# A graph layer on eight cores: two gathered tiles are dealt anew over the DMA engines' lanes and fetched ahead of two others

## The chip, the cores and the metric

The kernel runs on the 8 cores of one Trainium2 chip. Each core has five engines with queues of their own: PE (TensorE, matmuls), DVE (VectorE), ACT (ScalarE), POOL (GpSimd) and SP (SyncE), and 16 DMA engines, called lanes below. No core talks to another. The metric is the device time of the slowest core in microseconds, as the median of several executions; less is better.

## What is computed

The reference is one layer of a graph network over 4096 nodes with 256 features. `x` is 4096x256, `adj` a 4096x4096 matrix of zeros and ones whose low numbered nodes have many edges, all in float32.

```python
h = jnp.maximum(_layernorm(x, axis=-1), 0.0)
A = adj + jnp.eye(N, dtype=adj.dtype)
deg = A.sum(axis=1)
dinv = jnp.where(deg > 0, jax.lax.rsqrt(deg), 0.0)
A = A * dinv[:, None] * dinv[None, :]
R = h[:SIZE_U] @ weightr
D = h[SIZE_U:] @ weightd
out = A @ jnp.concatenate([R, D], axis=0) + bias
return x + jax.nn.leaky_relu(out, negative_slope=0.01)
```

## The kernel before, in words

**Tiles.** A core owns 512 nodes and computes their rows of the output. The 3584 other nodes are 28 tiles of 128 (`OTHERS`), one node to a partition. The host hands over the columns of `adj` between all nodes and the own ones (`adjT`, 8 MB). For the weight of a neighbour the core needs the neighbour's degree, so the sum over its whole row of `adj` (16 KB), and its row of `x`. A node without an edge to the core's own nodes is not needed.

**Gathers.** SP loads `adjT` first. `find_needed` (lines 356 to 363) takes the maximum over each node's columns on DVE and writes into `fetch` the node's row number, or a number beyond the bound where it isn't needed. POOL then issues one indirect DMA per tile in the order 0 to 27 (lines 235 to 255), which leaves out rows beyond the bound. A tile's 128 partitions belong to the lanes in eights (`engine_of`: lane 8*(p//64) + (p//4)%8); the host deals the nodes over the lanes, but which of them are needed is chance. Tiles 0 to 23 bring `x` and `adj` rows (17 KB) from `table`; tiles 24 to 27 (`DIRECT`) only `adj` rows, as their `x` is loaded beforehand; tile 27 comes in three parts (`LAST_PARTS`). There are six buffers (`RING`): the issue for tile t waits until DVE (`dve_taken`) and ACT (`act_summed`) are through with tile t - 6.

**Each tile.** ACT sums 2176 of the 4096 columns (`sum_tile`, line 267), DVE the others (line 368). DVE also takes mean and variance (`bn_stats`, line 382) and writes the rectified row to `g` (`rectify`, line 374), of which there are eight (`BUFS`): `rectify(t)` waits for PE to have added tile t - 8. For groups of tiles (`GROUPS`) DVE makes degrees (`take_degrees`, lines 397 to 392), ACT the square root (line 280), DVE the scales `c` (lines 407 to 410), and ACT scales `g` (line 288). PE adds the tile: `add_tile` (line 600) takes two matmuls of 512 columns; a float32 matmul shows as two passes in the timeline, so a tile is x4.

**In between.** PE's queue holds other work at fixed places of the tile loop (lines 681 to 693): the own rows (`add_own`, line 622), the transposes of the direct tiles' features (`turn_direct`, line 647, first behind tile 4) and their product with the weights (`weigh_direct`, line 657), for which ACT copies results (lines 296 and 300), and `weigh_first` behind tile 15, the product of the first half's sum with the weights. DVE takes that sum from PE with `take_z(0)` behind its tile 16 (line 522).

**The end.** Tiles 24 to 27 need only a scale of their own: sum, root, scale (`scale_direct`, line 458), then `add_direct` on PE (line 666), four matmuls of 256 columns. `weigh_second` (line 626) weighs the second half's sum, for which DVE takes the sum with `take_z(1)`. PE's queue ends with `add_direct(0)`, `weigh_second`, `add_direct(1)`, `(2)` and `(3)`. The results go through ACT, DVE and SP out.

All queues are in order; nothing but the code's order and the semaphores decides when something runs.

## Time and profile before

| what | us |
|---|---|
| median of three runs (lowest, highest) | 160.74 (159.42, 161.15) |
| the profiled execution | 159.44 |
| its span on the slowest core, core 2 | 157.6 |
| spans of the eight cores | 154.1 to 157.6 |
| PE busy, of 157.6 | 108.3 |
| DVE busy | 109.2 |
| ACT busy | 86.5 |

The span goes from a core's first to its last instruction; the execution's time has 1.84 us around it. Of the chain of work that ended last, followed back from the last instruction, 47% are transfers, 21% ACT, 15% PE and 7% DVE. Times in a timeline are counted from the span's start. A row of it has start, duration, engine, line, operation, result and operands, shape, and a count of merged instructions; in brackets how long the engine was idle before and who ended that. Busy time alone says little here, since each stage is held up by something else: what matters is who waits for whom in which stretch.

### The profile page before, as it was taken

The page shows a single profiled execution, that of the slowest core. Times are in us where ns is not written, and L with a number is a line of the kernel's source. Part 1 is how long each engine was busy: PE and PEld are TensorE (multiplying, and loading weights), DVE is VectorE, ACT ScalarE, POOL GpSimd, SP SyncE. Part 2 cuts the span into 40 slices and gives each one's busy share as a digit, 9 for nine tenths or more (in the row PEclk, how much of TensorE's full clock was granted, in tenths as well). Part 3 has the DMA queues.
Part 4 walks back from the last instruction along what each step waited for, and adds up shares of the span by engine and source line. Part 5 has one row for each costly group of instructions (what it writes and reads, how often), then busy time and mean ns, then how long its engine had stood idle before and what let it go on. Part 6 is the DMA issues. An engine that isn't in the chain of part 4 may idle for free.

```text
span 157.6 us, 1229 instructions; the slowest of 8 cores (154.1 to 157.6 us)
## 1 busy us (share of the span) xinstructions
PE 108.3 (69%) x290; PEld 47.3 (30%) x290; DVE 109.2 (69%) x329; ACT 86.5 (55%) x118; POOL 46.1 (29%) x44
## 2 busy tenths in 40 slices
PE   0002999999924000499298899979999996599660
PEld 0000111112104000244043456635464441258440
DVE  0599697793896284999830759743898955698763
ACT  8993000000578263995805969693296775644740
POOL 8992000572116222207230223301224381000000
PEclk9999999999997555569969999999999999999999
DMA  4999999999999999987999999999999999962003
GB/s 116 247 289 314 326 310 345 333 357 310 329 345 345 331 309 327 349 314 271 345 309 309 311 360 314 331 327 336 349 323 337 337 313 310 335 260 87 12 0 133
DMA packets 6137, 45.74 MB, mean 290 GB/s; under 512 B 2236, under 2 KB 2237, under 8 KB 3063
## 3 DMA queue, kind: packets, MB, share of 16 engines
q0 software_dynamic: 4256, 35.18, 66.3%
q1 hardware_dynamic: 1874, 10.49, 21.2%
q14 instruction: 5, 0.04, 0.1%
q8 instruction: 2, 0.03, 0.1%
HBM read 71.83 MB, written 0.52 MB: 459 GB/s over the span
## 4 chain that ended last, share of the span: by engine, by line
DMA 47%; ACT 21%; PE 15%; DVE 7%; issue 4%; SPq 2%; POOL 1%; POOLq 0%; DVEq 0%
DMA slots<-table,fetch 19%; ACT slots L267 15%; DMA adjT<-columns 15%; DMA slots<-last,fetch 12%; PE z_ps L600 10%; ACT g L288 4%; PE z_ps L622 3%; SPq L208 1%; PE list_ps L657 1%; DVE own_rows L582 1%; DVE own_rows L585 1%; ACT relu_turned L296 1%; DVE z_sb L522 1%; POOL slots L248 1%; ACT root L280 1%
## 5 line engine op out<-in xcount | busy, mean ns | idle before, releaser
L267 ACT ACTIVATE slots<-slots 128x2176 f32<-128x2176 f32 (+4 forms) x30 | 55.4, 1846 | 41.0 <-DMA slots<-table,fetch 38.9
L600 PE MATMUL z_ps<-adjT,g 128*128 128x512 f32 x96 | 46.2, 626 | 22.1 <-ACT g L288 22.1
L244 POOL DMA_INDIRECT slots<-table,fetch x24 | 26.2, 1092 | 74.7 <-ACT slots L267 38.3
L591 PE MATMUL deg_ps<-adjT,ones 128*1 128x512 f32 x64 | 29.3, 619 | 15.0 <-DMA adjT<-columns 15.0
L368 DVE SCALAR_TENSOR_TENSOR slots<-slots 128x960 f32<-128x960 f32 (+4 forms) x30 | 33.1, 1106 | 0.8 <-DMA slots<-direct_rows,fetch 0.8
L600 PEld LDWEIGHTS z_ps<-adjT,g 128*128 128x128 f32 x96 | 18.4, 199 | 44.1 <-ACT g L288 24.6
L382 DVE BATCH_NORM_STATS2 stats<-slots 128x6 f32<-128x256 f32 x24 | 10.1, 422 | 12.5 <-DMA slots<-table,fetch 12.5
L359 DVE TENSOR_REDUCE most<-adjT 128x4 f32<-128x2048 f32 x7 | 16.0, 2281 | 2.5 <-DMA adjT<-columns 2.5
L591 PEld LDWEIGHTS deg_ps<-adjT,ones 128*1 128x1 f32 x64 | 5.5, 86 | 37.8 <-issue 37.8
L288 ACT ACTIVATE g<-g,c 128x256 f32<-128x256 f32 x24 | 10.8, 497 | 3.7 <-DVE c L410 3.7
L262 ACT ACTIVATE slots<-ones 128x4352 f32<-128x4352 f32 x3 | 11.2, 3812 | 0.0
L232 POOL MEMSET slots<- 128x4352 f32 x3 | 11.0, 3715 | 0.0
L407 DVE TENSOR_TENSOR square<-root 128x2 f32<-128x2 f32 (+1 forms) x10 | 1.6, 162 | 11.6 <-ACT root L280 11.6
L374 DVE TENSOR_SCALAR g<-slots,meanvar 128x256 f32<-128x256 f32 x24 | 8.5, 353 | 0.9
L280 ACT ACTIVATE root<-inverse 128x2 f32<-128x2 f32 (+2 forms) x14 | 2.8, 197 | 11.2 <-DVE inverse L392 7.4
L622 PE MATMUL z_ps<-adjT,own_rows 128*128 128x512 f32 x16 | 8.7, 669 | 0.0
L248 POOL DMA_INDIRECT slots<-direct_rows,fetch x3 | 4.1, 1357 | 7.8 <-ACT slots L267 7.1
L488 DVE TENSOR_SCALAR own_rows<-xs,meanvar 128x256 f32<-128x256 f32 x4 | 6.2, 1616 | 0.0
L666 PE MATMUL y_ps<-direct,adjT 128*128 128x256 f32 x16 | 4.3, 393 | 2.3 <-DVE direct L458 2.3
L522 DVE TENSOR_TENSOR z_sb<-z_ps,dinv_row 128x512 f32<-128x512 f32 x4 | 2.6, 685 | 4.6 <-PE z_ps L600 4.6
L267 ACT ACTIVATION_READ_ACCUMULATOR slots<-slots 128x1 f32 x30 | 5.6, 188 | 0.0
L486 DVE TENSOR_SCALAR own_in<-meanvar 128x4 f32<-128x4 f32 x1 | 5.4, 5393 | 0.0
(82 smaller groups left out, 104.0 us busy)
## 6 DMA issues: line engine op xcount, KB each, us to landing
adjT<-columns SPq DMA_DIRECT2D x7, 1024.0 KB, 19.3
adjT<-own_columns SPq DMA_DIRECT2D x1, 1024.0 KB, 9.7
xs<-x_own SPq DMA_DIRECT2D x1, 512.0 KB, 4.9
direct<-x_direct SPq DMA_DIRECT2D x1, 512.0 KB, 6.8
w_sb<-weights SPq DMA_DIRECT2D x1, 512.0 KB
out<-own_rows SPq DMA_DIRECT2D x2, 256.0 KB, 2.1
slots<-table,fetch POOLq DMA_INDIRECT x24, 18.9
slots<-direct_rows,fetch POOLq DMA_INDIRECT x3, 19.5
```

The source lines that it names most:

```text
L232: nc.gpsimd.memset(slots[:, s, :], 0.0).then_inc(slot_cleared[s], 1)
L244: nc.gpsimd.indirect_dma_start(out=slots[:, t % RING, :], out_offset=None, in_=table[:, :], in_offset=at, bounds_check=DIRECT[0] * P - 1, ...
L262: nc.scalar.activation(slots[:, s, :], ones[:, 0:1].broadcast_to([P, ROW]), ACT.Copy, scale=0.0).then_inc(slot_cleared[s], 1)
L267: nc.scalar.activation(cols, cols, ACT.Copy, accum_out=total).then_inc(act_summed, 1)
L288: nc.scalar.activation(g[:, t % BUFS, :], g[:, t % BUFS, :], ACT.Copy, scale=c[:, t:t + 1]).then_inc(g_ready, 1)
L359: step(nc.vector.tensor_reduce(most[:, s], adjT[:, s, :], AX_X, ALU.max, apply_absolute_value=True))
L368: return mark(nc.vector.scalar_tensor_tensor(out=left, in0=left, scalar=0.0, in1=right, op0=ALU.add, op1=ALU.add, accum_out=total))
L374: return nc.vector.tensor_scalar(g[:, t % BUFS, :], x_rows(t), meanvar[:, t, 0:1], 0.0, ALU.subtract, ALU.max)
L382: read = mark(nc.vector.bn_stats(stats[:, t, :], x_rows(t)))
L591: ins = pe.matmul(colsum_ps, ones[:, 0:1], adjT[:, t, :], start=(first and t == t0), stop=(last and t == t1 - 1))
L600: ins = pe.matmul(z_ps[:, half, k, :], g[:, t % BUFS, k * P:(k + 1) * P], adjT[:, t, :], start=first, stop=last)
L622: pe.matmul(z_ps[:, o // OWN_HALF, k, :], g_own[:, o, k * P:(k + 1) * P], adjT[:, OTHERS + o, :], start=False, stop=False)
```

## The change

Tiles 24 and 25 (`ROUTED`) are no longer gathered with each node in its own partition. The core counts for each lane the rows that all the other tiles need there, and then gives the needed rows of tile 24 to the lanes with the fewest, up to eight a lane, and those of tile 25 on top of that. DVE makes the counts (`count_rows`, `rank_needed` behind tile 12), PE compares them by matmuls against small constant tables (`compare_levels`, `rank_nodes`), and DVE turns the result into a permutation (`make_route`, `lane_map`) and row numbers for the gather. POOL's order is now 0 to 21, 24, 25, 22, 23, 26, 27 (`ORDER`), and ACT and DVE sum the tiles in that order. The sums of the two tiles come out in permuted partitions; PE brings them back with `lane_map` (`return_sums`, behind tile 21), and DVE makes their degrees (`take_returned`, ahead of its tile 23) and scales (`scale_routed`). `add_direct(0)` and `add_direct(1)` both stand ahead of `weigh_second` now. POOL makes the constant tables at the start, DVE finishes them in `make_route_tables` ahead of tile 0.

```diff
+ROUTED = DIRECT[:2]
+ORDER = tuple(range(ROUTED[0] - 2)) + ROUTED + tuple(range(ROUTED[0] - 2, ROUTED[0])) + DIRECT[2:]
+NEEDS_AFTER = 12
+FIRST_ROUTE_AFTER = 13
+SECOND_ROUTE_AFTER = 15
+RANKS_AFTER = 5
+SECOND_LEVELS_AFTER = 7
...
-            for t in range(OTHERS):
-                pool.wait_ge(fetch_ready, t + 1)
+            for n, t in enumerate(ORDER):
+                if t in ROUTED:
+                    pool.wait_ge(route_ready, ROUTED.index(t) + 1)
+                else:
+                    pool.wait_ge(fetch_ready, t + 1)
...
+            def count_rows(n):
+                rows = rows_here[:, n:n + 1]
+                nc.vector.tensor_scalar(rows_wide[:], ones[:, 0:ENGINES], rows, None, ALU.mult)
+                nc.vector.tensor_scalar(rows_by_engine[:], id_row[:, 0:ENGINES], engine_col[:], rows, ALU.is_equal,
+                                        ALU.mult).then_inc(rows_counted, 1)
+
+            def rank_needed():
+                dve.wait_ge(dinv_row_made, 1)
+                step(nc.vector.tensor_scalar(most[:], picked[:], 0.0, None, ALU.is_lt))
+                rows = rows_here[:, 0:1]
+                step(nc.vector.tensor_reduce(rows, most[:, 0:ROUTED[0]], AX_X, ALU.add))
+                step(nc.vector.scalar_tensor_tensor(out=rows, in0=most[:, LAST - 1:LAST], scalar=rows,
+                                                    in1=most[:, LAST:], op0=ALU.add, op1=ALU.add))
+                count_rows(0)
+                for n, t in enumerate(ROUTED):
+                    nc.vector.tensor_scalar(dinv_diag[:, 2 + n, :], ranking[:], most[:, t:t + 1], None,
+                                            ALU.mult).then_inc(ranking_ready, 1)
+
+            def make_route(n):
+                t = ROUTED[n]
+                dve.wait_ge(ranks_made, 1)
+                dve.wait_ge(levels_made, n + 1)
+                step(nc.vector.tensor_scalar(lower[:], levels(n), float(LANES), float(2 * LANES), ALU.max, ALU.min))
+                step(nc.vector.tensor_reduce(place[:, n:n + 1], lower[:], AX_X, ALU.add))
+                step(nc.vector.tensor_scalar(lane_map(n), ranks[:, n * P:(n + 1) * P], place[:, n:n + 1], None,
+                                             ALU.is_equal))
+                step(nc.vector.tensor_tensor(dinv_diag[:, 2 + n, :], lane_map(n), id_row[:], ALU.mult))
+                step(nc.vector.tensor_reduce(source[:, n:n + 1], dinv_diag[:, 2 + n, :], AX_X, ALU.add))
+                nc.vector.tensor_scalar(fetch[:, t:t + 1], source[:, n:n + 1], float(NONE + n * P), None,
+                                        ALU.add).then_inc(route_ready, 1)
+                if n == 0:
+                    step(nc.vector.scalar_tensor_tensor(out=rows_here[:, 1:2], in0=source[:, 0:1], scalar=0.0,
+                                                        in1=rows_here[:, 0:1], op0=ALU.is_lt, op1=ALU.add))
+                    count_rows(1)
+
+            def take_returned():
+                s = slice(ROUTED[0], ROUTED[-1] + 1)
+                dve.wait_ge(returned, 1)
+                step(nc.vector.tensor_scalar(degree[:, s], routed_degrees, 1.0, None, ALU.add))
+                invert_degrees(s)
...
             for t in range(DIRECT[0]):
+                if t == ROUTED[0] - 2:
+                    for n in range(len(ROUTED)):
+                        sum_routed(ROUTED[n])
                 take_tile(t)
+                if t == ROUTED[0] - 2:
+                    take_returned()
...
+                if t == NEEDS_AFTER:
+                    rank_needed()
+                if t == FIRST_ROUTE_AFTER:
+                    make_route(0)
+                if t == SECOND_ROUTE_AFTER:
+                    make_route(1)
...
+            def rank_nodes():
+                pe.wait_ge(ranking_ready, len(ROUTED))
+                pe.matmul(ranks, ones[:], dinv_diag[:, 2:2 + len(ROUTED), :].rearrange("p n q -> p (n q)"),
+                          start=True, stop=True).then_inc(ranks_made, 1)
+
+            def compare_levels(n):
+                pe.wait_ge(rows_counted, n + 1)
+                pe.matmul(levels(n), same_engine[:], rows_wide[:], start=True, stop=False)
+                pe.matmul(levels(n), ones[:], rows_by_engine[:], start=False, stop=False)
+                pe.matmul(levels(n), ident[:], tie_order[:], start=False, stop=True).then_inc(levels_made, 1)
+
+            def return_sums():
+                pe.wait_ge(act_summed, turn(ROUTED[-1]) + 1)
+                pe.wait_ge(routed_summed, len(ROUTED))
+                pe.wait_ge(relu_turned_ready, len(DIRECT))
+                for n, t in enumerate(ROUTED):
+                    pe.matmul(routed_degrees[:, n:n + 1], lane_map(n), sum_dve[:, t:t + 1], start=True, stop=False)
+                    ins = pe.matmul(routed_degrees[:, n:n + 1], lane_map(n), sum_act[:, t:t + 1], start=False,
+                                    stop=True)
+                ins.then_inc(returned, 1)
...
                 add_tile(t)
                 if t == SPREAD_AFTER:
                     spread_dinv()
+                if t == ROUTED[0] - 3:
+                    return_sums()
+                if t == RANKS_AFTER:
+                    compare_levels(0)
+                    rank_nodes()
+                if t == SECOND_LEVELS_AFTER:
+                    compare_levels(1)
...
             add_direct(0)
+            add_direct(1)
             weigh_second()
-            for n in range(1, len(DIRECT)):
+            for n in range(2, len(DIRECT)):
                 add_direct(n)
```

On PE, this is the stretch from the first turn (`deg_ps` from `direct`) over tiles 5 and 6 (`z_ps` from `g`) to the own rows and the first weighing, in the kernel before:

```order
L647 MATMUL deg_ps<-ident,direct 128x128 [waits direct_relu]
L647 MATMUL deg_ps<-ident,direct 128x128
L600 MATMUL z_ps<-adjT,g 128x512 [waits g_ready]
L600 MATMUL z_ps<-adjT,g 128x512
L600 MATMUL z_ps<-adjT,g 128x512 [waits g_ready]
L600 MATMUL z_ps<-adjT,g 128x512
L622 MATMUL z_ps<-adjT,own_rows 128x512 [waits own_ready]
L622 MATMUL z_ps<-adjT,own_rows 128x512
L657 MATMUL list_ps<-w_sb,relu_turned 128x256 [waits relu_turned_ready,consts_in]
```

The same stretch of PE's queue with the change:

```order
L805 MATMUL deg_ps<-ident,direct 128x128 [waits direct_relu]
L805 MATMUL deg_ps<-ident,direct 128x128
L737 MATMUL z_ps<-adjT,g 128x512 [waits g_ready]
L737 MATMUL z_ps<-adjT,g 128x512
L763 MATMUL y_ps<-rows_wide,same_engine 128x16 [waits rows_counted]
L764 MATMUL y_ps<-rows_by_engine,ones 128x16
L765 MATMUL y_ps<-tie_order,ident 128x16
L758 MATMUL y_ps<-dinv_diag,ones 128x256 [waits ranking_ready]
L737 MATMUL z_ps<-adjT,g 128x512 [waits g_ready]
L737 MATMUL z_ps<-adjT,g 128x512
L780 MATMUL z_ps<-adjT,own_rows 128x512 [waits own_ready]
L780 MATMUL z_ps<-adjT,own_rows 128x512
```

Between tiles 5 and 6 now stand three matmuls that wait for DVE's counts and one that waits for DVE's ranking. A group of the same three stands between tiles 7 and 8, behind the second turn; on PE with the change:

```order
L805 MATMUL deg_ps<-ident,direct 128x128 [waits direct_relu]
L805 MATMUL deg_ps<-ident,direct 128x128
L737 MATMUL z_ps<-adjT,g 128x512 [waits g_ready]
L737 MATMUL z_ps<-adjT,g 128x512
L763 MATMUL y_ps<-rows_wide,same_engine 128x16 [waits rows_counted]
L764 MATMUL y_ps<-rows_by_engine,ones 128x16
L765 MATMUL y_ps<-tie_order,ident 128x16
L737 MATMUL z_ps<-adjT,g 128x512 [waits g_ready]
L737 MATMUL z_ps<-adjT,g 128x512
```

Before, tile 8 followed tile 7 with nothing between. On DVE, tile 22 (`bn_stats` with `got4`) is followed by tile 23 (`got5`) in the kernel before:

```order
L382 BN_STATS stats<-slots 128x6 [waits got4]
L368 SCALAR_TENSOR_TENSOR slots,sum_dve<-slots 128x960
L385 BN_AGGR meanvar<-stats 128x2 [waits dve_step]
L374 TENSOR_SCALAR g<-slots,meanvar 128x256 [waits tile_added,dve_step]
L382 BN_STATS stats<-slots 128x6 [waits got5]
L368 SCALAR_TENSOR_TENSOR slots,sum_dve<-slots 128x960
L385 BN_AGGR meanvar<-stats 128x2 [waits dve_step]
L374 TENSOR_SCALAR g<-slots,meanvar 128x256 [waits tile_added,dve_step]
```

With the change, on DVE, where tiles 24 and 25 have the buffers 4 and 5 and tiles 22 and 23 the buffers 0 and 1:

```order
L433 SCALAR_TENSOR_TENSOR slots,sum_dve<-slots 128x1280 [waits got4]
L433 SCALAR_TENSOR_TENSOR slots,sum_dve<-slots 128x1280 [waits got5]
L450 BN_STATS stats<-slots 128x6 [waits got0]
L433 SCALAR_TENSOR_TENSOR slots,sum_dve<-slots 128x960
L453 BN_AGGR meanvar<-stats 128x2 [waits dve_step]
L442 TENSOR_SCALAR g<-slots,meanvar 128x256 [waits tile_added,dve_step]
L592 TENSOR_SCALAR degree<-deg_ps 128x2 [waits returned]
L457 SCALAR_TENSOR_TENSOR product<-degree,spread 128x2 [waits dve_step]
L459 RECIPROCAL inverse<-product 128x2 [waits dve_step]
L460 SCALAR_TENSOR_TENSOR inverse<-degree,inverse 128x2 [waits dve_step]
L450 BN_STATS stats<-slots 128x6 [waits got1]
L433 SCALAR_TENSOR_TENSOR slots,sum_dve<-slots 128x960
```

The two routed tiles' sums stand ahead of tile 22, and between tiles 22 and 23 DVE waits for `returned`, which PE gives behind tile 21.

## Rows read from the trace of the kernel before

**Rows 1.** The page's throughput of core 2 in 40 equal slices of its span.

```profile
GB/s 116 247 289 314 326 310 345 333 357 310 329 345 345 331 309 327 349 314 271 345 309 309 311 360 314 331 327 336 349 323 337 337 313 310 335 260 87 12 0 133
```

**Rows 2.** Timeline of ACT, core 2: the sum of the last part.

```profile
148.06 0.51 ACT L267 ACTIVATE slots<-slots 128x384 f32<-128x384 f32 x1
```

**Rows 3.** Timeline of PE, core 2, from its small matmuls to tile 21.

```profile
48.91 1.79 PE L610 MATMUL deg_ps<-ones,deg_row 1*128 1x1 f32 x8 [4.68 <-ACT deg_row L316]
...
83.71 0.61 PE L647 MATMUL deg_ps<-ident,direct 128*128 128x128 f32 x4
...
87.19 1.98 PE L600 MATMUL z_ps<-adjT,g 128*128 128x512 f32 x4 [1.15 <-ACT g L288]
...
91.59 0.61 PE L647 MATMUL deg_ps<-ident,direct 128*128 128x128 f32 x4
92.03 3.60 PE L600 MATMUL z_ps<-adjT,g 128*128 128x512 f32 x8
...
127.32 5.31 PE L600 MATMUL z_ps<-adjT,g 128*128 128x512 f32 x12
```

**Rows 4.** Timeline of PE, core 6: the first turn, and tiles 19 to 21.

```profile
84.89 0.61 PE L647 MATMUL deg_ps<-ident,direct 128*128 128x128 f32 x4
...
128.49 5.31 PE L600 MATMUL z_ps<-adjT,g 128*128 128x512 f32 x12
```

**Rows 5.** PE's waits from 86 to 133 us, core 2: total, times, longest.

```profile
PE z_ps L600 <- ACT g L288: 1.1, 1, 1.1
PE list_ps L657 <- ACT relu_turned L296: 0.8, 1, 0.8
```

**Rows 6.** Timeline of DVE, core 2: scales, then tiles 12, 13 and 14.

```profile
87.66 0.16 DVE L407 TENSOR_TENSOR square<-root 128x2 f32<-128x2 f32 x1 [7.61 <-ACT root L280]
...
88.12 0.42 DVE L382 BATCH_NORM_STATS2 stats<-slots 128x6 f32<-128x256 f32 x1
...
90.74 0.42 DVE L382 BATCH_NORM_STATS2 stats<-slots 128x6 f32<-128x256 f32 x1
...
95.20 0.42 DVE L382 BATCH_NORM_STATS2 stats<-slots 128x6 f32<-128x256 f32 x1
```

**Rows 7.** Timeline of PE, core 2, behind tile 21: first instruction of each step.

```profile
135.76 3.70 PE L600 MATMUL z_ps<-adjT,g 128*128 128x512 f32 x8 [3.14 <-ACT g L288]
139.63 1.10 PE L666 MATMUL y_ps<-direct,adjT 128*128 128x256 f32 x4 [0.16 <-DVE direct L458]
...
141.55 1.13 PE L626 MATMUL y_ps<-w_sb,z_sb 128*128 128x256 f32 x4
...
145.10 1.03 PE L666 MATMUL y_ps<-direct,adjT 128*128 128x256 f32 x4
...
151.11 1.10 PE L666 MATMUL y_ps<-direct,adjT 128*128 128x256 f32 x4 [0.62 <-DVE direct L458]
```

**Rows 8.** One line's view, DVE on 128x128: ns least/median/most, first and last start.

```profile
L507 DVE TENSOR_SCALAR dinv_diag<-ident,dinv_own x4: 281/284/324, 65.9 to 66.5; 128x128 f32<-128x128 f32 x4
```

**Rows 9.** DVE's waits from 76 to 133 us, core 2: take_z(0).

```profile
DVE z_sb L522 <- PE z_ps L600: 4.6, 1, 4.6
```

**Rows 10.** Timeline of DVE, core 2: tile 23.

```profile
131.46 0.43 DVE L382 BATCH_NORM_STATS2 stats<-slots 128x6 f32<-128x256 f32 x1 [2.65 <-DMA slots<-table,fetch]
```

**Rows 11.** The chain that ended last, core 2 (start, us, what): tile 27's first part.

```profile
126.19 19.64 DMA slots<-last,fetch
```

**Rows 12.** Timelines of PE behind waits: cores 0, 5 and 4, in this order.

```profile
134.59 5.14 PE L600 MATMUL z_ps<-adjT,g 128*128 128x512 f32 x8 [4.52 <-ACT g L288]
...
76.42 3.46 PE L600 MATMUL z_ps<-adjT,g 128*128 128x512 f32 x4 [3.08 <-ACT g L288]
...
76.49 1.98 PE L600 MATMUL z_ps<-adjT,g 128*128 128x512 f32 x4 [3.08 <-ACT g L288]
```

**Rows 13.** Stretch of core 0: length, busy PE, PEld, DVE, ACT, POOL, granted clock, DMA share, GB/s.

```profile
134.00:138.00 4.00, 3.41 (x5) 1.63 (x6) 2.67 (x10) 2.58 (x5) 0.00 (x0) 0.57 0.94 326
```

**Rows 14.** Timeline of POOL, core 2: the issue of tile 25, the 26th.

```profile
119.64 0.99 POOL L248 DMA_INDIRECT slots<-direct_rows,fetch  x1 [0.73 <-issue]
```

More of the change, by code:

```diff
@@ L105, in build_program @@
         warm = sb("warm", [P, 1])
+        same_engine = sb("same_engine", [P, P])
+        ranking = sb("ranking", [P, P])
+        id_row = sb("id_row", [P, P])
+        tie_order = sb("tie_order", [P, ENGINES])
+        engine_col = sb("engine_col", [P, 1])
+        order_col = sb("order_col", [P, 1])
+        rows_here = sb("rows_here", [P, 2])
+        rows_wide = sb("rows_wide", [P, ENGINES])
+        rows_by_engine = sb("rows_by_engine", [P, ENGINES])
+        lower = sb("lower", [P, ENGINES])
+        place = sb("place", [P, len(ROUTED)])
+        source = sb("source", [P, len(ROUTED)])
         most = sb("most", [P, OTHERS])
@@ L144, in build_program @@
         consts_in = sem("consts_in")
+        route_consts = sem("route_consts")
+        ranking_ready = sem("ranking_ready")
+        ranks_made = sem("ranks_made")
+        rows_counted = sem("rows_counted")
+        levels_made = sem("levels_made")
+        route_ready = sem("route_ready")
+        routed_summed = sem("routed_summed")
+        returned = sem("returned")
         got = [sem(f"got{s}") for s in range(RING)]
@@ L183, in build_program, with turn, slot @@
         out_done = sem("out_done")
+        def turn(t):
+            return ORDER.index(t)
+        def slot(t):
+            return turn(t) % RING
         def x_rows(t):
-            return slots[:, t % RING, 0:C]
+            return slots[:, slot(t), 0:C]
         def columns(t, a, b):
-            return slots[:, t % RING, C + a:C + b]
+            return slots[:, slot(t), C + a:C + b]
         def arrived(t):
-            return 16 * (t // RING + 1)
+            return 16 * (turn(t) // RING + 1)
         def y_block(b):
@@ L197, in build_program, with levels, lane_map @@
         turned_block = deg_ps[:, 0:C]
+        engine_row, order_row = dinv_diag[:, 0, :], dinv_diag[:, 1, :]
+        ranks = y_ps[:, 1, 0:len(ROUTED) * P]
+        routed_degrees = deg_ps[:, 0:len(ROUTED)]
+        def levels(n):
+            return y_ps[:, 0, n * ENGINES:(n + 1) * ENGINES]
+        def lane_map(n):
+            return dinv_diag[:, n, :]
         weighed_block = list_ps[:, 0:C]
@@ L397, in take_degrees @@
                 nc.vector.tensor_scalar(spread[:, s], meanvar[:, s, 1], EPS, None, ALU.add)
-                dve.wait_ge(act_summed, t1)
+                dve.wait_ge(act_summed, turn(t1 - 1) + 1)
                 dve.wait_ge(dve_step, steps[0])
@@ L558, in _ @@
                     scale_columns(DIRECT[t - SCALE_COLUMNS_AT])
-            for n in range(2):
-                sum_direct(DIRECT[n])
-                if n == 1:
-                    take_z(1)
-                add_direct_sums(DIRECT[n])
-                invert_direct(DIRECT[n])
-                scale_direct(n)
+            scale_routed()
+            take_z(1)
             sum_direct(DIRECT[2])
```

91 lines of the change are left out of this document (65 added, 26 removed).

## Prediction, made before the changed kernel ran

> **What bounds the kernel now.** I read the throughput of the DMA engines by slice first, then what waits for the last transfers, then the timelines and waits of PE and DVE from 76 us on. The first view says that the gathers run at 310 to 350 GB/s, at 335 in the slice before 138 us, and then fade: 260, 87 and 12 GB/s in the three slices from 138 us [rows 1]. A few lanes still work while the others are done. ACT sums the last third of tile 27 at 148.06 us [rows 2], 9.5 us before the end at 157.6. So on core 2 the last few microseconds hang on uneven lanes.
>
> The timelines say something else about the 50 us before that. On core 2 PE ends the first turn of `direct` at 83.71 + 0.61 = 84.32 us and the matmuls of tile 21 at 127.32 + 5.31 = 132.63 us [rows 3]: 48.3 us. On core 6 it is 84.89 + 0.61 = 85.50 and 128.49 + 5.31 = 133.80 us [rows 4]: 48.3 us again, though the cores have other transfers. Between 86 and 133 us PE waits for only 1.1 + 0.8 us in all [rows 5]. So in this stretch PE is full, and whatever makes it wait there comes out at tile 21 unshortened. That is the part to look at, since two of the three new PE steps are put into its first ten microseconds and the third at its end.
>
> **What the change does to the lanes.** Counting from the inputs the needed rows per lane (a partition's lane by `engine_of`), the fullest lane of core 2 has 142 rows and the mean is 127.7. Filling tiles 24 and 25 into the emptiest lanes leaves 132. No byte is added. Left at 138 us on core 2 are 260 + 87 + 12 GB/s for slices of 3.94 us (157.6 / 40), 1414 KB, or 4.2 us at 335 GB/s [rows 1], so the gathers could end at 142.2 us; the fullest lane's 4.3 rows of 16.4 KB above the mean, at a sixteenth of 335 GB/s, make 145.6 the other bound. The gain of this alone is 2 to 6 us.
>
> **First wait.** `compare_levels(0)` stands on PE behind tile 5 and waits for `rows_counted`, which DVE gives behind tile 12. PE is through with tile 5 at 87.19 - 1.15 = 86.04 us [rows 3]. DVE cannot be earlier than now: it stands at `square` until 87.66 us for a root from ACT (7.61 us idle), and begins tile 13 at 90.74 us [rows 6]. There `rank_needed` now begins. Its three dependent steps cost 0.2 us each (the three small operations from 87.66 to the next at 88.12 us [rows 6]), the two of `count_rows` 0.25, so the counts are there at 91.6. PE waits 5.6 us. Then three level matmuls of two passes: a turn of four passes with 128 columns takes 92.03 - 91.59 = 0.44 us to the next instruction [rows 3], so six passes 0.66; at the pace of eight one-column passes in 1.79 us [rows 3] it would be 1.34. I take 0.66, the nearer shape. The ranking matmul has 256 columns in two passes, 2 x 0.22 (sixteen such passes go from 141.55 to 145.10 [rows 7]). Tile 6 begins at 91.6 + 0.05 + 0.66 + 0.44 = 92.75 instead of 87.19: **5.6 us late**. Queued behind it are tile 6, the own rows, `weigh_direct(0)` and `turn_direct(1)`, for which ACT waits, and for ACT's root DVE.
>
> **Second wait.** `turn_direct(1)` ends at 91.59 + 0.61 = 92.20 us, now 97.8. From its end to DVE's tile 14 at 95.20 us [rows 3, 6] are 3.0 us (ACT copies, sums tile 13, takes the root; DVE makes scales). So `make_route(0)` begins at 100.8. Two steps of 0.2, three of 128x128 at 0.28 [rows 8] plus 0.05, 0.08 for `fetch`, 0.2 and 0.25: counts for the second level at 102.7. PE ends tile 7 half of 3.60 us after 92.03, so 93.83 before and 99.4 now; it waits 3.3 us, takes 0.66, and begins tile 8 at 103.4 instead of 93.83: **9.6 us late** in all. `make_route(1)` (1.6 us) hides in the 4.6 us in which DVE waits for PE before `take_z(0)` [rows 9]; without that cover it would cost its 1.6 us.
>
> **Third wait.** `return_sums` stands behind tile 21, and `take_returned` on DVE ahead of tile 23. Tile 21 ends at 142.2 on core 2. Eight one-column passes cost 0.9 (at 0.11) to 1.79 us [rows 3]; I take 0.9 and 0.2 for the result. DVE's four steps are 0.8. Only then, at 144.1, DVE takes tile 23, though it is in (131.46 us now [rows 10], 141.1 with the 9.6). From there to tile 22's matmuls it takes 135.76 - 131.46 = 4.3 us [rows 7, 10]. So PE goes on 6.2 us after tile 21, where it is 3.1 now.
>
> **The end.** After that PE has everything at once: tiles 22 and 23 with 139.63 - 135.76 = 3.87 us, two direct tiles at 141.55 - 139.63 = 1.92, `weigh_second` 145.10 - 141.55 = 3.55, one more direct tile 1.92; 13.2 in all. Then the last direct tile begins, which stands 157.6 - 151.11 = 6.5 us ahead of the end [rows 7]. In sum 6.2 + 13.2 + 6.5 = 25.9 us behind tile 21. Core 6 is last at tile 21: 133.80 + 9.6 + 25.9 = **169.3 us**. The gathers don't bind any more: the last tile's first issue at 126.19 takes 19.64 us to its landing [rows 11]; 9.6 later it lands at 155.4 us even so, and core 2's last direct tile begins at 142.2 + 6.2 + 13.2 = 161.6.
>
> **The clock.** Where PE waited long, its next matmuls ran slower: after 4.52 us tiles 22 and 23 took 5.14 us on core 0 [rows 12] against 3.70 [rows 7], and the granted clock of that stretch is 0.57, so mostly the lower level of 1.2 GHz [rows 13]. After 3.08 us one tile took 3.46 on core 5 and 1.98 on core 4 [rows 12]. So a wait of over 4 us costs some 1.45 us, one of 3 us that or nothing. Three waits of 5.6, 3.3 and 5.1 us (6.2 less the passes): 1.45 + 0.75 + 1.45 = **3.7 us**. The Trainium skill (TensorE: Matmul & The Clock Gate, "Why this matters for your kernels") asks for no long idle gaps between bursts of matmuls, as the array falls back to half rate. By that rule each of the three waits pays, 4.4 us by core 0's row; core 4's row shows a wait that didn't.
>
> **Sum.** 169.3 + 3.7 = 173.0 us of span. The profiled execution took 159.44 us with a span of 157.6, so 1.84 lies around it: **174.8 us**. (It stands 1.3 under the median of the three runs, 160.74.) With no clock loss it is 171.1; with 1.34 for each level step, 1.79 for the return and three full clock losses 178.
>
> **Rivals.**
> - *Only the first wait costs* (the second count is there when PE comes): 133.80 + 5.6 + 25.9 + 2.9 of clock + 1.84 = 170.0. Against it: ACT's sum of 2 us lies between the turn and DVE's root whatever happens.
> - *The gathers come late too.* Issues wait for DVE and ACT, so the slots are freed up to 9.6 us later. Tile 23 has the issue that stands at 119.64 [rows 14]; at 129.2, with the 19.64 us of [rows 11], it lands at 148.9, 4.8 us after DVE wants it at 144.1: 179.6. Against it: 19.64 us is the time of a full queue, and the queue would be short.
> - *No wait in mid-kernel*, only the third: 133.80 + 25.9 + 1.45 + 1.84 = 163.0. It needs DVE past tile 12 before PE is past tile 5, and [rows 3, 6] have it 4.7 us behind.
> - *Faster: the landing decides.* If PE and DVE keep up, the end is 9.5 us behind the last landing: 142.2 to 145.6 + 9.5 + 1.84 = 153.5 to 156.9, middle 155.2. It decides only where tile 21 plus 25.9 us comes before that, so with tile 21 done by 129.2 us; core 6 has it at 133.80 with no delay at all. The Trainium skill (DMA: Bandwidth & Descriptors, "Specifications") gives a core some 358 GB/s of HBM; by this the even drain would take 3.9 us, not 4.2, as an estimate.
>
> **Chances.** The sum as worked out 0.60, first wait only 0.10, late gathers 0.14, third wait only 0.09, landing 0.07. The forecast is 174.8 us. Its own bounds are 171.1 to 178; the range goes from 168, which takes in the first rival, to 180, which takes in late gathers, and leaves out the last two cases. One per cent, 1.6 us, is about what a measurement tells from no change: faster 0.07, same 0.04 (the lower part of the fourth case), slower 0.89.
>
> **What would show it.** PE idle some 5.6 us ahead of its first level matmul and 3.3 ahead of the next group, both ended by DVE; tile 21 ending 48.3 + 9.6 us behind the first turn; DVE idle ahead of `degree` from `deg_ps`, and PE idle 5 us ahead of tile 22; a chain that ends over PE, not DMA; lanes whose last pieces land close together, well before the end. Wrong if PE's idle time between tiles 5 and 21 stays near 2 us, or if tile 21 ends near 134 us.

## The result, and the profile after

| | before | changed |
|---|---|---|
| median of ten runs each, us | 160.06 | 178.12 |
| lowest and highest, us | 158.34 to 161.15 | 176.60 to 179.07 |
| profiled execution, us | 159.44 | 177.22 |
| its span on the slowest core, us | 157.6 (core 2) | 175.5 (core 7) |

The changed kernel is slower: the ratio is 1.1157, with a 95% interval from 1.1105 to 1.1209. The prediction was 174.8 us with a range of 168 to 180. Some executions of an eight-core program are disturbed; the ratios leave them out and the medians don't, so that the two can differ by some tenths of a per cent.

The page of the changed kernel, core 7: busy tenths of PE, granted clock and throughput in 40 slices of 4.39 us, and the chain that ended last.

```profile
PE   0006999999240009939429938999999998099990
PEclk9999999999855555999955795799999999957997
GB/s 125 261 303 317 323 340 340 338 325 331 318 333 333 330 298 347 198 314 325 298 311 311 226 20 226 270 151 306 189 213 289 306 308 308 331 250 6 0 0 120
PE 42%; DMA 31%; ACT 13%; DVE 6%; issue 3%; SPq 2%; POOLq 0%
```

Two things stand out against [rows 1]. The gathers fade out within two slices, with 331, 250 and 6 GB/s, and the slice with 6 begins 17.5 us ahead of the end: they no longer bind, and the chain runs over PE with 42% where it was 15%. And in mid-kernel the throughput falls to 20 GB/s in the slice from 100.9 us. The clock is at 5 to 7 tenths in the slices around it and once more near the end.

The timeline of PE on core 7, from the first turn to tile 8, and from tiles 19 to 21 to the last direct tile:

```profile
82.91 0.61 PE L805 MATMUL deg_ps<-ident,direct 128*128 128x128 f32 x4
83.35 1.88 PE L737 MATMUL z_ps<-adjT,g 128*128 128x512 f32 x4
91.20 0.61 PE L763 MATMUL y_ps<-rows_wide,same_engine 128*128 128x16 f32 x2 [5.97 <-DVE rows_by_engine L557]
...
92.51 1.20 PE L758 MATMUL y_ps<-dinv_diag,ones 128*128 128x256 f32 x2
93.50 3.62 PE L737 MATMUL z_ps<-adjT,g 128*128 128x512 f32 x4
...
100.21 0.61 PE L805 MATMUL deg_ps<-ident,direct 128*128 128x128 f32 x4
100.66 1.88 PE L737 MATMUL z_ps<-adjT,g 128*128 128x512 f32 x4
106.02 0.61 PE L763 MATMUL y_ps<-rows_wide,same_engine 128*128 128x16 f32 x2 [3.48 <-DVE rows_by_engine L557]
...
107.33 3.76 PE L737 MATMUL z_ps<-adjT,g 128*128 128x512 f32 x4
...
142.61 5.31 PE L737 MATMUL z_ps<-adjT,g 128*128 128x512 f32 x12
147.76 0.28 PE L772 MATMUL deg_ps<-sum_dve,dinv_diag 128*128 128x1 f32 x2
...
153.93 6.59 PE L737 MATMUL z_ps<-adjT,g 128*128 128x512 f32 x8 [5.23 <-ACT g L352]
...
169.00 1.03 PE L824 MATMUL y_ps<-direct,adjT 128*128 128x256 f32 x4
```

These rows answer to [rows 3, 4, 7]. All three waits are there: 5.97 us ahead of the first level matmul, 3.48 ahead of the second group, both ended by DVE's counts, and 5.23 ahead of tile 22. What follows each is slow: tile 6 takes 3.62 us and tile 8 3.76 (1.98 and half of 3.60 in [rows 3]), tiles 22 and 23 take 6.59 (3.70 in [rows 7]). From the end of the first turn, 83.52 us, to the end of tile 21, 147.92, it is 64.4 us instead of 48.3. The other cores show the same three waits within 0.4 us, but not the same slow matmuls: on cores 2, 5 and 7 this stretch takes 64.3 to 64.6 us, on the five others 61.6 to 62.0. On core 0, tiles 6 and 8:

```profile
94.99 2.91 PE L737 MATMUL z_ps<-adjT,g 128*128 128x512 f32 x4
...
106.81 3.31 PE L737 MATMUL z_ps<-adjT,g 128*128 128x512 f32 x4
```

Stretches of core 7 (length, then busy time of PE, PEld, DVE, ACT and POOL with instruction counts, granted clock, DMA share, GB/s):

```profile
91.00:100.00 9.00, 8.80 (x20) 5.09 (x21) 2.38 (x9) 0.00 (x0) 0.12 (x1) 0.59 0.85 289
100.00:106.00 6.00, 2.54 (x10) 1.21 (x8) 2.36 (x13) 5.52 (x9) 0.99 (x1) 0.93 0.08 35
106.00:111.00 5.00, 4.98 (x11) 2.91 (x12) 4.29 (x15) 0.13 (x1) 0.99 (x1) 0.50 0.78 265
154.00:161.00 7.00, 7.00 (x11) 3.21 (x12) 1.58 (x4) 3.20 (x5) 0.00 (x0) 0.59 0.32 133
```

A granted clock of 0.50 is the lower level of 1.2 GHz for the whole stretch; behind each wait the array was mostly there. From 91 to 100 us ACT does nothing at all. Its timeline says why: it stands in the queue for PE's first weighing, which is behind tile 6.

```profile
100.41 0.37 ACT L364 COPY direct<-list_ps 128x256 f32<-128x256 f32 x1 [10.79 <-PE list_ps L815]
```

While ACT waits 10.79 us it frees no buffer, POOL has none to issue into, and the gathers run dry: a DMA share of 0.08 from 100 to 106 us.

### The profile page after: what moved, and what is told of

Read it like the earlier page. It is cut to its first block, busy times and chain, and to the rows that moved or that the text cites. A ratio compares the mean times of both kernels' runs of the same rounds, so it can differ in the third digit from the quotient of the medians.

```text
span 175.5 us, 1301 instructions; the slowest of 8 cores (170.6 to 175.5 us)
## 1 busy us (share of the span) xinstructions
PE 119.3 (68%) x312; PEld 54.7 (31%) x312; DVE 114.4 (65%) x350; ACT 86.3 (49%) x117; POOL 47.9 (27%) x50
## 4 chain that ended last, share of the span: by engine, by line
PE 42%; DMA 31%; ACT 13%; DVE 6%; issue 3%; SPq 2%; POOLq 0%
PE z_ps L737 23%; DMA slots<-table,fetch 18%; DMA adjT<-columns 13%; ACT slots L331 9%; PE z_ps L780 4%; ACT g L352 2%; PE z_ps L784 2%; PE y_ps L784 2%; PE list_ps L815 2%; PE y_ps L824 2%; SPq L255 2%; PE z_ps L824 1%; DVE own_rows L719 1%; ACT relu_turned L360 1%; DVE own_rows L722 1%
## 5 line engine op out<-in xcount | busy, mean ns | idle before, releaser
L737 PE MATMUL z_ps<-adjT,g 128*128 128x512 f32 x96 | 52.8, 700 | 21.6 <-ACT g L352 21.6
L728 PE MATMUL deg_ps<-adjT,ones 128*1 128x512 f32 x64 | 30.1, 634 | 14.9 <-DMA adjT<-columns 14.9
L737 PEld LDWEIGHTS z_ps<-adjT,g 128*128 128x128 f32 x96 | 20.8, 225 | 45.0 <-ACT g L352 22.8
L364 ACT COPY direct<-list_ps 128x256 f32<-128x256 f32 x4 | 1.4, 359 | 17.2 <-PE list_ps L815 17.2
L780 PE MATMUL z_ps<-adjT,own_rows 128*128 128x512 f32 x16 | 8.2, 640 | 0.0
L763 PE MATMUL y_ps<-rows_wide,same_engine 128*128 128x16 f32 x4 | 1.2, 385 | 9.5 <-DVE rows_by_engine L557 9.5
L312 POOL DMA_INDIRECT slots<-direct_rows,fetch x3 | 3.5, 1170 | 13.5 <-DVE g L442 10.0
```

The costliest lines, as they stand in the source:

```text
L728: ins = pe.matmul(colsum_ps, ones[:, 0:1], adjT[:, t, :], start=(first and t == t0), stop=(last and t == t1 - 1))
L737: ins = pe.matmul(z_ps[:, half, k, :], g[:, t % BUFS, k * P:(k + 1) * P], adjT[:, t, :], start=first, stop=last)
L780: pe.matmul(z_ps[:, o // OWN_HALF, k, :], g_own[:, o, k * P:(k + 1) * P], adjT[:, OTHERS + o, :], start=False, stop=False)
```

## The experiments

A time is the median of a kernel's runs, and its ratio is to the kernel before in runs on the same chip. That kernel took 158.17 us in the runs beside the first four experiments, 157.30 beside the next four and 157.58 beside the last four. The changed kernel's own 178.12 us comes from a chip on which the kernel before took 160.06, so ratios are compared, not microseconds, and rows of two chips are compared by their lengths more than by their starts.

**1. The level steps later on PE.**

```diff
-RANKS_AFTER = 5
-SECOND_LEVELS_AFTER = 7
+RANKS_AFTER = 7
+SECOND_LEVELS_AFTER = 9
```

> Only the places of the level steps on PE change: the first level step and the ranking stand behind tile 7 instead of tile 5, the second behind tile 9 instead of tile 7. Own theory: the two waits for DVE's counts, with the slow clock behind them, are all that makes tile 21 late. DVE then has both counts before PE comes, PE idles under 1 us ahead of each, tile 21 ends 48.3 + 1.8 (the steps' own work) = 50 us behind the first turn instead of 64.4, and the time falls by 14.3 us: 163.8 us. Rival, the gathers' new order or their later issues make PE late: PE's idle time goes to other waits, and the time stays above 172 us. Rival, DVE's added steps hold ACT's roots back, so that PE waits for scales: between the two, 166 to 172 us.

Measured: 163.44 us, ratio 1.0327 (1.0250 to 1.0403). PE's timeline on core 0, the slowest:

```profile
84.16 0.61 PE L805 MATMUL deg_ps<-ident,direct 128*128 128x128 f32 x4
...
94.19 0.29 PE L763 MATMUL y_ps<-rows_wide,same_engine 128*128 128x16 f32 x2
...
129.35 5.31 PE L737 MATMUL z_ps<-adjT,g 128*128 128x512 f32 x12
...
140.67 5.88 PE L737 MATMUL z_ps<-adjT,g 128*128 128x512 f32 x8 [5.23 <-ACT g L352]
```

The level matmul has no wait in its brackets any more, and tile 21 ends 134.66 - 84.77 = 49.9 us behind the turn (expected 50). Two numbers give back 8 of the 12 per cent: the two waits in mid-kernel, with what hangs on them, are most of the loss. The third wait is as long as before, 5.23 us.

**2. The waits filled.** Matmuls that nobody reads, on PE ahead of both level steps and behind the returned sums.

```diff
+            def keep_busy(count, copied):
+                pe.wait_ge(*((weighed_copied, copied) if copied else (dinv_row_ready, 1)))
+                for _ in range(count):
+                    pe.matmul(list_ps[:, C:], ident[:], adjT[:, 0, 0:C], start=True, stop=True)
...
                     return_sums()
+                    keep_busy(11, 4)
...
+                    keep_busy(12, 0)
                     compare_levels(0)
...
+                    keep_busy(7, 1)
                     compare_levels(1)
```

> The changed kernel with its three waits, but PE runs 12, 7 and 11 matmuls of 256 columns that nobody reads (some 0.45 us each) ahead of the two level steps and behind the returned sums, so that it is not idle there. Own theory: the waits stay, but the clock does not fall behind them: the first level step and ranking take 1.1 us instead of 2.3, tile 6 1.98 instead of 3.62, the next own rows 0.7 less, the second level step 0.65 less, tile 8 and what follows 2.3 less, tiles 22 and 23 2.9 less: 9.5 us less in sum, 169 us. Rival, the slow matmuls come from power drawn by all cores or from traffic on the chip and not from the idle time: they stay slow, and the time stays within 1 per cent of 178 us or rises.

Measured: 168.59 us, ratio 1.0703 (1.0629 to 1.0777). PE's timeline on core 2, the slowest:

```profile
83.06 0.61 PE L810 MATMUL deg_ps<-ident,direct 128*128 128x128 f32 x4
...
92.56 1.88 PE L737 MATMUL z_ps<-adjT,g 128*128 128x512 f32 x4
...
136.33 5.31 PE L737 MATMUL z_ps<-adjT,g 128*128 128x512 f32 x12
...
147.78 3.70 PE L737 MATMUL z_ps<-adjT,g 128*128 128x512 f32 x8 [0.49 <-ACT g L352]
```

and the granted clock in the stretches behind the waits (columns as above):

```profile
91.00:100.00 9.00, 8.64 (x33) 5.52 (x34) 2.54 (x9) 2.87 (x6) 0.27 (x1) 1.00 0.88 309
148.00:155.00 7.00, 7.00 (x26) 4.65 (x26) 4.30 (x14) 3.76 (x7) 0.00 (x0) 1.00 0.42 160
```

PE still stands in the same three places until DVE or ACT is ready, but the clock stays at 1.00, tile 6 takes 1.88 us and tiles 22 and 23 take 3.70. Tile 21 ends 141.64 - 83.67 = 58.0 us behind the turn instead of 64.4. So 6.4 us in mid-kernel and 6.59 - 3.70 = 2.9 behind the third wait are the price of the clock on core 7, 9.3 us. All eight cores of the filled kernel take 58.0 us to tile 21, so the same sum gives 9.1 to 9.4 us on cores 2, 5 and 7 of the changed kernel and 6.4 to 6.9 on the five others. In the ratio 4.5 points come back, some 7 us: over 4 per cent of the time, with work added, which the rival (power or traffic) can't explain.

**3. The returned sums taken behind tile 23.** `CLOSED` becomes `GROUPS + ((24, 26),)`, ACT takes that root behind tile 23, and:

```diff
                 take_tile(t)
-                if t == ROUTED[0] - 2:
-                    take_returned()
...
                         scales_of_group(i)
+                if t == ROUTED[0] - 1:
+                    take_returned()
```

> The level steps stay where the change has them. DVE takes the returned sums behind tile 23 and its scales instead of ahead of tile 23, and ACT takes their root behind tile 23 too. Own theory: DVE takes tile 23 while PE is still at tile 21, PE idles 2 us ahead of tile 22 instead of 5.2, the clock does not fall and tiles 22 and 23 take 3.7 us instead of 6.6; together 5.9 us less: 172.2 us. Rival, the wait moves to the first direct tile, whose scales hang on the same returned sums: less than 2 us gained, 176 us or more.

Measured: 175.96 us, ratio 1.1130 (1.1064 to 1.1196); the changed kernel's interval overlaps with it. The own theory fell. DVE's timeline on core 1, the slowest, at tile 23, then PE's at tile 22:

```profile
149.07 0.43 DVE L450 BATCH_NORM_STATS2 stats<-slots 128x6 f32<-128x256 f32 x1 [4.45 <-DMA slots<-table,fetch]
```

```profile
153.38 5.76 PE L737 MATMUL z_ps<-adjT,g 128*128 128x512 f32 x8 [6.97 <-ACT g L352]
```

DVE is free for tile 23 now, and the tile isn't in. Behind the wait for the returned sums lay a second one, for tile 23's transfer, that ends at about the same time. On cores 0, 3, 5, 6 and 7 of that execution PE's wait did fall, to between 3.6 and 4.4 us, and tiles 22 and 23 to between 5.2 and 5.4; but the slowest cores set the time. The rival in the expectation, a wait moved to the first direct tile, is not it either: PE idles ahead of tile 22 as before.

**4. Edits 1 and 3 together.**

```diff
-RANKS_AFTER = 5
-SECOND_LEVELS_AFTER = 7
+RANKS_AFTER = 7
+SECOND_LEVELS_AFTER = 9
...
+                if t == ROUTED[0] - 1:
+                    take_returned()
```

> Both edits together: level steps behind tiles 7 and 9, returned sums taken behind tile 23. Own theory: the two gains add, 178.1 - 14.3 - 5.9 = 157.9 us, PE is busy without a long wait to its last tile, and with 160.1 us of the kernel before the two are about 1 per cent apart. Rival, once PE is early the gathers decide again: the end stands 9.5 us behind the last landing as before, and the even lanes give 153 to 157 us. Rival, the gains do not add: 163 us or more.

Measured: 162.57 us, ratio 1.0298 (1.0237 to 1.0360), not told apart from edit 1 alone: the gains don't add, as the second rival had it, and the own theory's 157.9 us is missed. Core 2, DVE at tile 23 and PE at tile 22:

```profile
135.46 0.43 DVE L450 BATCH_NORM_STATS2 stats<-slots 128x6 f32<-128x256 f32 x1 [2.46 <-DMA slots<-table,fetch]
```

```profile
139.78 5.87 PE L737 MATMUL z_ps<-adjT,g 128*128 128x512 f32 x8 [4.98 <-ACT g L352]
```

With PE early in mid-kernel tile 23 still comes at 135.46 us, where it was 131.46 on that core of the kernel before [rows 10]. What is left of the loss, 3 per cent, now has a name to test: tile 23 is gathered two turns later.

**5. The order undone.** Edits 1 and 3, and tiles 24 and 25 behind 22 and 23 again, still filled by lanes. Their return stands behind tile 23 and ahead of the second weighing.

```diff
-ORDER = tuple(range(ROUTED[0] - 2)) + ROUTED + tuple(range(ROUTED[0] - 2, ROUTED[0])) + DIRECT[2:]
+ORDER = tuple(range(OTHERS))
...
-            add_direct(0)
-            add_direct(1)
             weigh_second()
-            for n in range(2, len(DIRECT)):
+            for n in range(len(DIRECT)):
```

> The kernel with both edits (level steps behind tiles 7 and 9, returned sums behind tile 23), and the order of gathers undone: tiles 24 and 25 are still filled by lanes, but come behind tiles 22 and 23; the returned sums are added behind tile 23, then the second weighing, then the four direct tiles. Own theory: with both edits DVE waits 2.5 us for tile 23, which lands two turns later than in the kernel before (135.46 us on core 2, 131.46 there), and PE then has 13 us of work left; with the order undone tile 23 lands near 131.5 us, tile 22 starts near 135.8 instead of 139.8, and the last direct tile starts at 150.7 instead of 154.1: 159 us, 3.5 less than the 162.6 with both edits, and within 1 per cent of the kernel before (158.2 in those runs). Rival, the late tile is due to later issues and not to the order: it lands at 135 us here too, and the time stays at 162 us or above. Rival, the return of the sums lies bare behind tile 25 and takes the gain back: 161 us or more with tile 22 at 135.8.

Measured: 157.07 us, ratio 0.9977 (0.9936 to 1.0017): the whole loss is gone, and nothing is gained. Core 2, DVE at tile 23 and PE at tile 22 and the last direct tile:

```profile
128.56 0.42 DVE L448 BATCH_NORM_STATS2 stats<-slots 128x6 f32<-128x256 f32 x1
```

```profile
133.90 3.70 PE L733 MATMUL z_ps<-adjT,g 128*128 128x512 f32 x8 [1.44 <-ACT g L352]
...
148.22 1.10 PE L820 MATMUL y_ps<-direct,adjT 128*128 128x256 f32 x4 [0.62 <-DVE direct L528]
```

DVE takes tile 23 without a wait, PE waits 1.44 us ahead of tile 22, and the clock doesn't fall: 3.70 us. POOL issues tile 23 at 112.68 us here, as the 24th tile, and at 121.02 in experiment 4, as the 26th, both on core 2. That the late tile comes from the order, and not from issues that are late anyway, is shown by this; that all of the 3 per cent is the order is not, since the return was moved with it.

**6. The lanes by themselves.** As 5, but every needed row of the two tiles stays in its own partition.

```diff
-                step(nc.vector.tensor_scalar(lane_map(n), ranks[:, n * P:(n + 1) * P], place[:, n:n + 1], None,
-                                             ALU.is_equal))
+                step(nc.vector.tensor_scalar(lane_map(n), ident[:], most[:, t:t + 1], None,
+                                             ALU.mult))
```

> The same as the run with the order undone, but each needed row of tiles 24 and 25 stays on its own partition: the map of lanes is the identity, all steps of the change still run. This measures the filling of the lanes by itself. Own theory: PE's work behind tile 23 sets the end and not the last landing, so that even lanes bring at most 1.5 us: this kernel is 0 to 1.5 us slower than the filled one, while its last landings lie some 9 us apart instead of some 5. Rival, the last landing still decides: 3 us or more slower.

Measured: 157.54 us, ratio 1.0010 (0.9972 to 1.0048). The filling is worth 0.3 per cent here, which these runs can't tell from nothing. It is inside the 0 to 1.5 us of the own theory; the rival's 3 us are out. The wider spread of the last landings that was expected without the filling isn't seen: on seven of the eight cores the gathers of 5 and 6 end in the same of 40 slices.

**7. Work moved into the third wait.** Edit 1 on the change's own order; the returned sums are added behind tile 20, and:

```diff
-                if t == ROUTED[0] - 3:
+                if t == ROUTED[0] - 4:
                     return_sums()
+                if t == ROUTED[0] - 3:
+                    add_direct(0)
...
+                if t == ROUTED[0] - 1:
+                    scale_routed()
                 take_tile(t)
```

> The change's own order of gathers, level steps behind tiles 7 and 9; the returned sums are added behind tile 20, DVE scales the two routed tiles ahead of tile 23, and PE adds the first direct tile behind tile 21, in the time in which it waits for tile 22. Own theory: 1.9 us of work moves into that wait, the wait falls from 5 us to about 2, and tiles 22 and 23 take 3.7 us instead of 5.9: the last direct tile starts near 150.5 instead of 154.1, and the time is 159 us, 3.5 less than 162.6. Rival, tile 23 is held back by DVE's added work or the first direct tile's scales come late: 162 us or more.

Measured: 161.36 us, ratio 1.0275 (1.0198 to 1.0351), 0.5 per cent under edit 1 and not told apart from it. PE on core 2, the slowest:

```profile
134.76 1.10 PE L825 MATMUL y_ps<-direct,adjT 128*128 128x256 f32 x4 [0.32 <-DVE direct L599]
...
139.73 5.40 PE L738 MATMUL z_ps<-adjT,g 128*128 128x512 f32 x8 [3.01 <-ACT g L352]
```

The direct tile does run in the gap, but tile 22 still starts at 139.73, as tile 23 still comes late, and a rest of 3.01 us is enough for the clock to fall. The expected 3.5 us were too many; the rival's 162 us are nearer.

**8. The changed kernel again,** beside experiments 5 to 7.

> The changed kernel itself, on the same chip as the three others of this call, so that their times can be set against it: 1.116 times the kernel before, 176.5 us where that takes 158.2.

Measured: 176.02 us, ratio 1.1188 (1.1109 to 1.1266).

**9. DVE's steps earlier instead of PE's later.** PE's order is the change's own.

```diff
-NEEDS_AFTER = 12
-FIRST_ROUTE_AFTER = 13
+NEEDS_AFTER = 10
+FIRST_ROUTE_AFTER = 11
```

> The changed kernel with only two numbers changed: DVE counts the needed rows behind its tile 10 instead of 12, and makes the first routed tile's map behind tile 11 instead of 13. PE's order stays that of the change. Own theory: the needed rows are known long before, DVE idles 7.4 us behind tile 10 anyway, so the first counts are there at 80 us and the second at 89 us, ahead of PE in both places; PE's two waits of 6.0 and 3.5 us vanish as they did where the level steps were moved later on PE: 163 us (163.4 there). Rival, DVE's two steps now delay tiles 11 and 12 and with them the scales that PE waits for: 166 us or more.

Measured: 165.52 us, ratio 1.0445 (1.0351 to 1.0538). PE on core 3, the slowest, then DVE at tile 23:

```profile
84.80 0.29 PE L763 MATMUL y_ps<-rows_wide,same_engine 128*128 128x16 f32 x2
...
92.67 0.29 PE L763 MATMUL y_ps<-rows_wide,same_engine 128*128 128x16 f32 x2
...
126.23 5.31 PE L737 MATMUL z_ps<-adjT,g 128*128 128x512 f32 x12
...
143.07 5.65 PE L737 MATMUL z_ps<-adjT,g 128*128 128x512 f32 x8 [10.74 <-ACT g L352]
```

```profile
138.76 0.43 DVE L450 BATCH_NORM_STATS2 stats<-slots 128x6 f32<-128x256 f32 x1 [2.33 <-DMA slots<-table,fetch]
```

The other end of the same handshake does it too: no wait at either level step, tile 21 done at 131.54 us. PE then waits 10.74 us for tile 22's scales, which hang on tile 23's landing. The rival (scales late in mid-kernel) isn't seen; its time is half met, for another reason.

**10 to 12. Is there more in even lanes when PE is early?** ACT stands 5.5 us for the first turn, which PE does behind tile 4 and the own rows, here on core 7 of experiment 5:

```profile
83.31 0.37 ACT L360 COPY relu_turned<-deg_ps 128x256 f32<-128x256 f32 x1 [5.53 <-PE deg_ps L801]
```

With the turn moved to tile 3 neither waits for the other there. The edit goes into the kernel before (10), into experiment 5 (11), and into experiment 6, without the filling (12).

```diff
                     spread_dinv()
+                    turn_direct(0)
...
-                if not odd and 0 <= n < len(DIRECT):
+                if not odd and 1 <= n < len(DIRECT):
                     turn_direct(n)
```

> The kernel before with one PE step moved: the first turn of direct stands behind the spread of dinv at tile 3 instead of behind tile 4 and the own rows, since ACT stands 5.5 us waiting for it there (77.8 to 83.3 us) and DVE 7 to 8 us behind ACT. Own theory: PE and ACT come 3 to 5 us earlier in mid-kernel, but the last landing decides the kernel before, and the gathers are bound by the DMA engines: 0 to 2 us less, 155.5 to 157.5 where the kernel before takes 157.3. Rival, the stall also holds back the issues of the gathers: 3 to 5 us less, 152 to 154 us.

> The kernel with the order of gathers undone, level steps behind tiles 7 and 9 and filled lanes, and the first turn of direct moved to tile 3 as well. Own theory: there PE's work sets the end; PE comes 3 to 5 us earlier until the landings stop it, and as the lanes are filled evenly the last landing lies lower than in the kernel before: 153 to 155 us, 1 to 2 us less than the kernel before with the turn moved. Rival, filled lanes are worth nothing at the end: equal to the kernel before with the turn moved, or slower by the return of the sums (2 us).

> The same as the run with the order undone and the turn moved, but with the identity as the map of lanes, so that tiles 24 and 25 are not filled by lanes while every step still runs. Own theory: where PE is early the landing decides, so the filling shows here if anywhere: 1 to 2 us slower than the filled one. Rival, the spread of the landings has other causes than the row counts: no difference over 0.5 us.

Measured: 157.78 us, ratio 0.9990 (0.9948 to 1.0032) for the kernel before with the turn moved; 157.14, ratio 0.9954 (0.9906 to 1.0002) with filled lanes; 158.29, ratio 1.0005 (0.9963 to 1.0048) without the filling. Throughput by slice of 11, then of 12, both on core 2:

```profile
GB/s 159 258 281 340 325 338 346 335 355 318 338 345 332 350 323 325 359 300 260 363 325 305 343 336 327 359 345 341 318 314 353 350 320 315 324 252 68 0 0 135
```

```profile
GB/s 126 237 299 317 332 349 355 315 361 319 353 346 328 315 328 331 351 302 284 346 326 315 326 333 342 337 351 333 320 337 351 340 327 311 332 188 53 9 0 134
```

On this core the gathers end one slice sooner with filled lanes: 252 and 68 GB/s and then nothing, against 188, 53 and 9. But on core 6 it is the other way, 306, 207 and 21 with the filling against 236, 60 and nothing without, and on the six others they end in the same slice. Taken in stretches of 0.5 us, the fading from the last one over 280 GB/s to the end takes 6.5 us instead of 9.0 on core 2 and 4.5 instead of 7.0 on core 0, but 4.5 in both on core 6. So the effect that the change works for is there on some cores, and these runs don't show that the kernel gains by it. The 153 to 155 us expected for 11 were missed, and the rival, that filled lanes are worth nothing at the end, is nearer. Between 11 and 12 the own theory had 1 to 2 us and the rival under 0.5; the ratios differ by 0.5 per cent, 0.8 us, which decides for neither. Moving the turn gained nothing that can be told from no change, which leaves out the rival's 3 to 5 us for 10. In both pairs (5 against 6, 11 against 12) the filled kernel is ahead by 0.3 to 0.5 per cent, with intervals that overlap. No version here is measurably faster than the kernel before.

## Why the prediction was right, and where it was wrong

**What binds.** Right. Tile 21 stood in lockstep with the first turn, and what makes PE wait there comes out at its end. With the waits gone it comes 49.9 us behind the turn (experiment 1), with waits but no clock loss 58.0 (experiment 2), where the prediction's 48.3 + 9.6 says 57.9.

**The three waits.** Right in place, releaser and length: 5.6, 3.3 and 5.1 us were predicted, 5.97, 3.48 and 5.23 measured on core 7. `make_route(1)` was hidden as predicted; the wait for `take_z(0)` behind it fell from 4.6 us [rows 9] to 3.09 on core 7:

```profile
124.12 1.29 DVE L652 TENSOR_TENSOR z_sb<-z_ps,dinv_row 128x512 f32<-128x512 f32 x2 [3.09 <-PE z_ps L737]
```

**The clock.** This is the step that failed: "a wait of over 4 us costs some 1.45 us, one of 3 us that or nothing ... = 3.7 us". Measured are 9.3 us on core 7, 6.4 in mid-kernel and 2.9 behind tile 21, and 6.4 to 6.9 on the five milder cores. The mechanism was right and its size was off by a factor of 1.7 to 2.5. The price was taken from one row of core 0 [rows 12], in which two tiles lost 1.44 us; on core 7 tile 6 alone lost 1.6 and tile 8 2.0, and the third wait stretched tiles 22 and 23 from 3.70 to 6.59 us. The level steps fell under it too: on core 7 with the ranking 93.50 - 91.20 = 2.30 us, and 107.33 - 106.02 = 1.31 for the second group, where 1.10 and 0.66 had been taken at the full clock. Of the Trainium skill's rule (TensorE: Matmul & The Clock Gate, "Why this matters for your kernels"), that long idle gaps between bursts of matmuls send the array back to half rate, the prediction said that by it each of the three waits pays. The trace agrees, with 0.59, 0.50 and 0.59 behind them.

In ratios: the sum without any clock loss, 171.1 us, is 1.073 times the 159.44 of the profiled execution, and the filled kernel measured 1.0703. With 3.7 it is 1.096, and the changed kernel measured 1.1157.

**The sum on core 7.** The turn ended 2.0 us earlier than on core 6 of the kernel before (83.52 for 85.50), the stretch to tile 21 took 4.3 more than the 57.9 + 2.2 expected, and the rest 27.6 where 25.9 + 1.45 = 27.35 was expected. 173.0 - 2.0 + 4.3 + 0.2 = 175.5, the span. An early start hid half of the clock's error in mid-kernel. Behind tile 21 another error hid it: from tile 22 to the last direct tile the prediction has 13.2 us at the full clock, and the filled kernel takes 159.94 - 147.78 = 12.2 on its core 2, since the rows that were added up have short waits in them. So that the forecast came out within 2 per cent of the measured ratio is in part luck.

**Tile 23.** The landing was wrong, and this is hidden in the total: "DVE takes tile 23, though it is in (131.46 us now, 141.1 with the 9.6)". The 9.6 us were added to the landing, but not the two turns by which the order puts the tile back. On core 7 and five others the tile is in when DVE comes, as predicted; on cores 2 and 5 DVE waits 0.3 to 0.5 us for it. Core 7, then core 2 with the transfer's row from its chain:

```profile
149.41 0.42 DVE L450 BATCH_NORM_STATS2 stats<-slots 128x6 f32<-128x256 f32 x1
```

```profile
148.46 0.43 DVE L450 BATCH_NORM_STATS2 stats<-slots 128x6 f32<-128x256 f32 x1 [0.32 <-DMA slots<-table,fetch]
...
133.58 14.86 DMA slots<-table,fetch
```

The rival of late gathers had this landing at 148.9 us, but by two errors that cancel: the issue came at 133.58 instead of 129.2, and the transfer took 14.86 us instead of 19.64. Its 179.6 us did not come, since the returned sums held DVE until about then anyway: two waits that end together cost one. For the same reason taking away the wait for the returned sums brought no faster kernel (experiments 3 and 4), until the order was undone too.

**The other rivals.** "Only the first wait" is out by the 3.48 us. "No wait in mid-kernel" is what experiment 1 made: 163.0 us, or 1.022 times 159.44, was its price, and 1.0327 was measured; the rest, 1.7 us, is about the 49.9 - 48.3 = 1.6 us that the stretch to tile 21 takes longer with the level steps in it, which this rival's sum leaves out. "The landing decides" is out, as the gathers faded out 17.5 us ahead of the end; and where all three waits are gone (experiments 5, 6, 11 and 12) the filled lanes brought 0.3 to 0.5 per cent, within the intervals. The 2 to 6 us that even lanes alone were to gain are not borne out by any of these runs.

## What to carry to other kernels

A step that needs an answer from another engine goes into an in-order queue where the answer is already there, and not where the code reads best: here two numbers that name the tile, on either side of the handshake, were worth 7 to 8 per cent. Price a wait on PE at its length plus the slow matmuls behind it, 2 to 3 us each on average in this kernel, and read that price from several rows and cores and not from the mildest. Before evening out a resource, work out what the end is worth if it were perfect; a tail of two or three slices at partial throughput promised 2 to 6 us and gave nothing that these runs can tell from no change.

## What the runs showed of the hardware

The length of a wait doesn't say by itself whether the clock falls, nor how much that costs. On core 2 of experiment 10 one wait of 2.63 us was followed by full speed and one of 2.67 by a slow start:

```profile
77.45 1.98 PE L600 MATMUL z_ps<-adjT,g 128*128 128x512 f32 x4 [2.63 <-ACT g L288]
...
133.85 5.34 PE L600 MATMUL z_ps<-adjT,g 128*128 128x512 f32 x8 [2.67 <-ACT g L288]
```

The same two tiles took 5.34 us behind 2.67 us of waiting, 5.65 behind 10.74 (experiment 9), 5.76 behind 6.97 (experiment 3) and 6.59 behind 5.23 (the changed kernel), so the loss was 1.6 to 2.9 us with no order by length. Shorter waits were enough too: in experiment 7 they took 5.40 us behind 2.18 us on core 0, and 3.70 behind 2.19 us on core 1. Matmuls that nobody reads, put into the waits, kept the clock at 1.00 and made a kernel with 60 more instructions on PE over 4 per cent faster.
